# A two-attention vision layer: 32-bit operands in both attentions, the patch embedding and the second feed-forward product, the first head mixing folded into the keys

**Trace summary.** How to read it: one execution, slowest core, us unless ns; L and a number is a source line. 1 busy time by engine, 2 the same in 40 slices (tenths; PEclk the granted TensorE clock), 3 DMA queues, 4 the chain that set the end, 5 groups by cost and what they waited for, 6 DMA issues and landing times.

```text
span 343.0 us, 8797 instructions
## 1 busy us (share of the span) xinstructions
PE 267.8 (78%) x3565; PEld 227.8 (66%) x3565; DVE 263.8 (77%) x549; ACT 185.1 (54%) x369; POOL 134.8 (39%) x172
## 2 busy tenths in 40 slices
PE   0765868787979978997799699959994969688595
PEld 0562656686669767977697589759973958476373
DVE  5778867668889997999999979997989684557323
ACT  3455343953976575657747764776387446223110
POOL 5306123337174265426542654264516333442101
PEclk9968699999999996999999989998999896899699
DMA  7971001000100001000200010000000000000000
GB/s 250 388 162 46 0 3 47 2 2 2 49 0 2 5 0 60 2 2 2 60 0 3 2 59 2 3 0 13 2 3 4 13 2 0 11 2 2 11 2 12
DMA packets 4892, 10.55 MB, mean 31 GB/s; under 512 B 1204, under 2 KB 2324, under 8 KB 4852
## 3 DMA queue, kind: packets, MB, share of 16 engines
q1 hardware_dynamic: 4852, 10.00, 9.1%
HBM read 9.21 MB, written 0.79 MB: 29 GB/s over the span
## 4 chain that ended last, share of the span: by engine, by line
DVE 40%; PE 28%; issue 15%; ACT 7%; POOL 6%; DMA 3%; SPq 1%; DVEq 0%; ACTq 0%; POOLq 0%
PE a_psum L996 5%; DVE mkd_hi L797 5%; PE b_psum L960 5%; DVE zd L838 3%; DMA wqkv_f<-in_w_qkv 3%; PE a_psum L965 3%; DVE xn L673 2%; DVE mrow_max L806 2%; DVE e L811 2%; PE a_psum L955 2%; DVE kd_hi L717 2%; PE a_psum L957 2%; PE b_psum L1143 2%; PE a_psum L956 2%; DVE k_lo L659 2%
## 5 line engine op out<-in xcount | busy, mean ns | idle before, releaser
L322 POOL TENSOR_TENSOR ve<-mv,eps_c 128x1 f32<-128x1 f32 x32 | 6.1, 190 | 99.0 <-DVE mv L668 99.0
L365 POOL TENSOR_TENSOR mkd_lo<-mqk_lo,head_mask 96x768 f16<-96x768 f16 x16 | 28.6, 1810 | 40.0 <-DVE mqk_lo L659 40.0
L797 DVE TENSOR_TENSOR mkd_hi<-mqk_hi,head_mask 96x768 f16<-96x768 f16 x16 | 28.1, 1792 | 0.0
L996 PE MATMUL a_psum<-h1s_hi,wqkv_hi 128*128 128x128 f16 x96 | 21.8, 227 | 5.6 <-DVE h1s_rest L702 2.9
L337 POOL TENSOR_TENSOR p<-e,row_inv 128x768 f32<-128x768 f32 x8 | 12.8, 1594 | 27.0 <-DVE row_inv L752 27.0
L965 PE MATMUL b_psum<-wp_hi 128*128 128x384 f16 x85 | 23.1, 368 | 0.0
L996 PE MATMUL a_psum<-h1s_rest,wqkv_lo 128*128 128x128 f16 x96 | 21.9, 228 | 0.0
L996 PE MATMUL a_psum<-h1s_rest,wqkv_hi 128*128 128x128 f16 x96 | 21.8, 228 | 0.0
L996 PE MATMUL a_psum<-h1s_lo,wqkv_hi 128*128 128x128 f16 x96 | 21.8, 227 | 0.0
L996 PE MATMUL a_psum<-h1s_hi,wqkv_lo 128*128 128x128 f16 x96 | 21.8, 227 | 0.0
L955 PE MATMUL a_psum<-wp_hi,x_hi 128*128 128x192 f16 x48 | 14.6, 305 | 9.0 <-DVE wp_lo L643 9.0
(11 more groups left out here) (218 smaller groups left out, 1188.7 us busy)
## 6 DMA issues: line engine op xcount, KB each, us to landing
x_f<-in_x SPq DMA_DIRECT2D x8, 384.0 KB, 3.2
wqkv_f<-in_w_qkv SPq DMA_DIRECT2D x3, 768.0 KB, 8.5
w_f<-in_w_ff SPq DMA_DIRECT2D x1, 768.0 KB, 10.9
out_h<-res SPq DMA_DIRECT2D x8, 96.0 KB, 1.6
wp_f<-in_w_patch SPq DMA_DIRECT2D x1, 576.0 KB, 5.2
wo_f<-in_w_out SPq DMA_DIRECT2D x1, 576.0 KB, 9.7
w_f<-in_w_ff SPq DMA_DIRECT2D x1, 576.0 KB, 12.8
rows_b<-in_row_vectors SPq DMA_DIRECT2D x1, 486.0 KB, 7.2
```

Source lines behind the costliest of these rows:

```text
L365: last = nc.gpsimd.tensor_tensor(keep(mkd_lo[:, half]), repeated(mqk_lo, half), head_mask[:, :, :, :], ALU.mult)
L797: last = nc.vector.tensor_tensor(keep(mkd_hi[:, half]), repeated(mqk_hi, half), head_mask[:, :, :, :], ALU.mult)
L996: last = nc.tensor.matmul(ps, left, right, start=(n == 0), stop=(n == len(steps) - 1))
```

**Timings so far.**

| | value |
|---|---|
| median of 3 runs | 344.14 us (342.65 to 344.58) |
| the profiled execution's own time | 344.86 us |
| its span | 343.0 us |
| TensorE busy | 267.8 us, 78% of the span |
| VectorE busy | 263.8 us, 77% |
| ScalarE busy | 185.1 us, 54% |
| GpSimd busy | 134.8 us, 39% |
| granted TensorE clock, mean | 0.93 |

**Computes.**

```python
# token layer: 12 heads of 64
t = patches(x) @ w_patch + b_patch                 # 768 -> 192
q, k, v = split(layernorm(t, g1, beta1) @ w_qkv)   # 3 x 768
o = softmax(hd(q) @ hd(k).T * 64 ** -0.5) @ hd(v)
t = o @ w_out + b_out + t
t = gelu(layernorm(t, g2, beta2) @ w_ff1 + b_ff1) @ w_ff2 + b_ff2 + t
# second attention: 12 heads of 16, heads mixed before and after the softmax
q, k, v = split(norm(t) @ W_qkv)
s = einsum('bhnd,bhmd->bhnm', q * 16 ** -0.5, k)
a = softmax(einsum('bhnm,hg->bgnm', s, W_l) + b_l)
a = einsum('bhnm,hg->bgnm', a, W_w) + b_w
a = a + lamb * (3 * (a - eye) @ a + a)
t = t + (a @ v) @ W_proj + b_proj
# quantised product, 192 -> 192
y = clip(round(norm(t) / 0.02), -128, 127) @ weight_int8 * 0.0002 + bias
result = t + y
```

**Patch.** The queries, keys, values and probabilities of the first attention, the patches and the activations of the second feed-forward product stay 32-bit numbers and go through one matmul each instead of three 16-bit ones, so their high and low parts are no longer written. The block-diagonal tiles of keys and values go: a head's product reads and writes its own 64 rows and columns of the array, and the values are computed directly in the layout that the attention reads. In the second attention `mix1` goes; the keys are multiplied by the weights of the first mixing for each of the 12 output heads (`mkw`, on VectorE, ScalarE and GpSimd), and `mscores` gives the mixed scores at once. The values stage now follows the scores and the shift by the row maximum. `mvd` and `zu` go, and the 3 lambda factor is multiplied into the values before the first application. The input tile has two buffers. Outside these stages the order of the lists is as it was.

```diff
             def key_blocks(t, done, prev):
 
-                pool.wait_ge(S["mqk_lo_ready"], done)
-                freed(pool, S["s_done"][1], prev)
-                for half in range(2):
-                    last = nc.gpsimd.tensor_tensor(keep(mkd_lo[:, half]), repeated(mqk_lo, half), head_mask[:, :, :, :], ALU.mult)
-                last.then_inc(S["mkd_lo_ready"], 1)
+                pool.wait_ge(S["mk_ready"], done)
+                freed(pool, S["mixed_done"], prev)
+                keys, weights = keys_by_head(mk_f[:, :], 1, slice(H6, HEADS))
+                nc.gpsimd.tensor_tensor(mkw[0:HALF, 1, H6:HEADS, :], keys, weights, ALU.mult).then_inc(S["mkw_pool_ready"], 1)
 
...
             def v_share(t, done, prev):
 
                 pool.wait_ge(S["v_f_ready"], done)
-                freed(pool, S["zd_ready"], prev)
-                nc.gpsimd.tensor_tensor(v_part[:, :], flat(v_f[:, :, :]), lam_v[:, :], ALU.mult).then_inc(S["v_part_ready"], 1)
+                if t >= 2:
+                    pool.wait_ge(S["u_done"], t - 1)
+                    pool.wait_ge(S["zd_ready"], t - 1)
+                v = v_f[:, :, :, :].rearrange("p i a d -> p (i a d)")
+                nc.gpsimd.tensor_tensor(v_react[:, t % 2].rearrange("p i a d -> p (i a d)"), v, lam_u[:, :], ALU.mult).then_inc(S["v_react_ready"], 1)
+                nc.gpsimd.tensor_tensor(v_part[:, t % 2].rearrange("p i a d -> p (i a d)"), v, lam_v[:, :], ALU.mult).then_inc(S["v_part_ready"], 1)
...
-            def mqk_split(t, done, prev):
-                hi_part(S["mqk_done"], bank(b1_psum, 1, 4 * P)[0:HALF], S["s_done"][1], S["mqk_hi_ready"], flat(mqk_hi[:, :, :]),
-                        done, prev, WEIGHT_DOWN)
+            def key_blocks(t, done, prev):
+
+                hi_part(S["mv_done"], b1_psum[0:HALF, 1, 0:P], S["mkw_pool_ready"], S["mk_ready"], mk_f[:, :], done, prev)
+                if isinstance(prev, int) and prev == 0:
+                    act.wait_ge(mix_ready, 1)
+                freed(act, S["mixed_done"], prev)
+                for g in range(H6):
+                    last = nc.scalar.activation(mkw[0:HALF, 1, g, :], b1_psum[0:HALF, 1, 0:P], ACT.Identity, scale=wl_c[:, 1, g:g + 1])
+                last.then_inc(S["mkw_act_ready"], 1)
 
...
-            def q_split(t, done, prev, j):
-                lo_part(S["q_hi_ready"][j], S["q_lo_ready"][j], q_lo[:, HB * j:HB * (j + 1), :], three(bank(a1_psum, j, HB * P)),
-                        q_hi[:, HB * j:HB * (j + 1), :], done, WEIGHT_DOWN)
-
-            def k_split(t, done, prev):
-                lo_part(S["k_hi_ready"], S["k_lo_ready"], two(k_lo[:, :, :]), a1_both, two(k_hi[:, :, :]), done, WEIGHT_DOWN)
-
-            def k_blocks(t, done, prev):
-                dve.wait_ge(S["k_lo_ready"], done)
-                freed(dve, S["scores_done"], prev)
-                for hd in range(2):
-                    rows = slice(hd * DH, (hd + 1) * DH)
-                    for dense, blocks in ((k_hi, kd_hi), (k_lo, kd_lo)):
-                        last = nc.vector.tensor_copy(blocks[rows, :, :, hd, :].rearrange("p i a m -> p a i m"),
-                                                     dense[rows, :, :].rearrange("p a (i m) -> p a i m", m=TOKENS))
-                last.then_inc(S["kd_ready"], 1)
-
-            def v_split(t, done, prev):
-                lo_part(S["v_hi_ready"], S["v_lo_ready"], two(v_lo[:, :, :]), a1_both, two(v_hi[:, :, :]), done, WEIGHT_DOWN)
+            def q_copy(t, done, prev):
+                copied(S["q_done"][1], three(bank(a1_psum, 1, HB * P)), S["scores_done"], S["q_ready"][1], q_f[:, HB:PAIRS, :], done, prev, WEIGHT_DOWN)
+
+            def k_copy(t, done, prev):
+                copied(S["k_done"][1], three(bank(a1_psum, 1, HB * P)), S["scores_done"], S["k_ready"][1], k_f[:, HB:PAIRS, :], done, prev, WEIGHT_DOWN)
+
+            def v_copy(t, done, prev):
+                copied(S["v_done"][1], bank(a1_psum, 1, HB * P), S["o_done"][1], S["v_ready"][1], flat(v_f1[:, 1, :, :]), done, prev, WEIGHT_DOWN)
...
-            def mqk_split(t, done, prev):
-                lo_part(S["mqk_hi_ready"], S["mqk_lo_ready"], flat(mqk_lo[:, :, :]), bank(b1_psum, 1, 4 * P)[0:HALF],
-                        flat(mqk_hi[:, :, :]), done, WEIGHT_DOWN)
-
             def key_blocks(t, done, prev):
 
-                dve.wait_ge(S["mqk_hi_ready"], done)
-                freed(dve, S["s_done"][1], prev)
-                for half in range(2):
-                    last = nc.vector.tensor_tensor(keep(mkd_hi[:, half]), repeated(mqk_hi, half), head_mask[:, :, :, :], ALU.mult)
-                last.then_inc(S["mkd_hi_ready"], 1)
-
-            def s_split(t, done, prev, j):
-                lo_part(S["s_hi_ready"][j], S["s_lo_ready"][j], flat(s_lo[0:HALF, j, :, :]), bank(b1_psum, j, BANK)[0:HALF],
-                        flat(s_hi[0:HALF, j, :, :]), done)
+                dve.wait_ge(S["mqk_done"], done)
+                if isinstance(prev, int) and prev == 0:
+                    dve.wait_ge(mix_ready, 1)
+                freed(dve, S["mixed_done"], prev)
+                keys, weights = keys_by_head(b1_psum[0:HALF, 0, 0:P], 0, slice(0, HEADS))
+                nc.vector.tensor_tensor(mkw[0:HALF, 0, :, :], keys, weights, ALU.mult).then_inc(S["mkw_left_ready"], 1)
+                nc.vector.tensor_scalar(flat(mq_f[0:HALF, :, :]), b1_psum[0:HALF, 0, P:3 * P], WEIGHT_DOWN, None, ALU.mult).then_inc(S["mq_ready"], 1)
...
             def z_blocks(t, done, prev):
 
                 dve.wait_ge(S["u_done"], done)
-                nc.vector.tensor_tensor(flat(zu[:, :, :]), bank(b2_psum, 0, DIM), lam_u[:, :], ALU.mult).then_inc(S["zu_ready"], 1)
-                dve.wait_ge(S["zu_ready"], done)
                 dve.wait_ge(S["v_part_ready"], done)
                 freed(dve, S["c_done"], prev)
-                v_share = v_part[:, :].rearrange("p (a c) -> p a c", a=PAIRS)
-                for i in range(TILE_IMAGES):
-                    for hd in range(2):
-                        toks, cols = slice(i * TOKENS, (i + 1) * TOKENS), slice(hd * D2, (hd + 1) * D2)
-                        last = nc.vector.tensor_tensor(zd[hd * TOKENS:(hd + 1) * TOKENS, i, :, cols], zu[toks, :, cols], v_share[toks, :, cols], ALU.add)
+                for hd in range(2):
+                    rows = slice(hd * TOKENS, (hd + 1) * TOKENS)
+                    last = nc.vector.tensor_tensor(zd[rows, :, :, hd * D2:(hd + 1) * D2].rearrange("p i a d -> p (i a) d"),
+                                                   b2_psum[rows, 0, 0:DIM].rearrange("p (k d) -> p k d", d=D2),
+                                                   v_part[rows, t % 2].rearrange("p i a d -> p (i a) d"), ALU.add)
                 last.then_inc(S["zd_ready"], 1)
...
             def patch(t, done, prev):
-                weights_ready("wp", prev)
-                pe.wait_ge(S["x_lo_ready"], done)
-                freed(pe, S["shifted_ready"], prev)
+                if isinstance(prev, int) and prev == 0:
+                    pe.wait_ge(LOADED[0][0], 16)
+                pe.wait_ge(S["x_loaded"][t % 2], 16 * (t // 2 + 1))
+                freed(pe, S["v_ready"][0], prev)
+                freed(pe, S["v_ready"][1], prev)
                 for a in range(BLOCKS):
-                    last = product(bank(a1_psum, 0, DIM), x_hi[:, a, :], x_lo[:, a, :], wp_hi[:, a, :], wp_lo[:, a, :],
-                                   a == 0, a == BLOCKS - 1)
+                    last = fp32_product(bank(a1_psum, 0, DIM), x_f[:, t % 2, a, :], wp_f[:, a, :], a == 0, a == BLOCKS - 1)
                 last.then_inc(S["patch_done"], 1)
...
             def keys(t, done, prev):
                 weights_ready("wk", prev)
                 for j in range(2):
-                    pe.wait_ge(S["q_lo_ready"][j], done)
-                    last = qkv_block(1, j)
-                last.then_inc(S["k_done"], 1)
+                    pe.wait_ge(S["q_ready"][j], done)
+                    qkv_block(1, j).then_inc(S["k_done"][j], 1)
 
             def values(t, done, prev):
                 weights_ready("wv", prev)
-                pe.wait_ge(S["k_lo_ready"], done)
+
+                def of_head(w, block, hd):
+                    return w[:, block, 2, :].rearrange("p (a h d) -> p a h d", h=2, d=DH)[:, :, hd, :]
+
+                steps = ((h1_hi, wqkv_hi, 0), (h1_hi, wqkv_lo, 0), (h1_lo, wqkv_hi, 0), (h1_rest, wqkv_hi, 1), (h1_rest, wqkv_lo, 1))
+                pe.wait_ge(S["shifted_ready"], done)
+                for i in range(TILE_IMAGES):
+                    for n, (act_part, w, block) in enumerate(steps):
+                        for hd in range(2):
+                            last = nc.tensor.matmul(a1_psum[hd * TOKENS:(hd + 1) * TOKENS, i, 0:HB * P], act_part[:, i * TOKENS:(i + 1) * TOKENS],
+                                                    of_head(w, block, hd), start=(n == 0), stop=(n == len(steps) - 1))
+                    last.then_inc(S["v_done"][i], 1)
+
```

(125 more changed lines are left out.)

303 lines of the change are left out of this document (109 added, 194 removed).

**Effect.** Slower: a run takes 5.7% more time than it did.

The changed kernel is slower: 365.09 us median (359.83 to 371.9), 1.057 of the kernel before (95% interval 1.047 to 1.067), where 307 us had been forecast. Times are medians of all executions and ratios compare fast ones alone, which differ by up to 1.1%. The profiled execution took 359.83 us with a span of 358.1 us; it was the fastest one, so its trace shows 15 of the 21 us.

What follows compares the result with a forecast made beforehand. VectorE was taken to set the pace before, TensorE to bound after, at 30 us a cycle: 27 us less over seven cycles, start perhaps 7 sooner, tail about 3 less; 344 - 37 = 307 us, range 288 to 334.

Steps and rivals of the forecast that it cites:

- Values now wait some 2 us for the shift: First attention's values on TensorE: behind the scores they would wait some 2 us for VectorE's shift.
- The wait ahead of the last product: TensorE's 3.20 us wait ahead of the last product was to shrink; no new size was given.
- that without VectorE's 10 us TensorE would bound at a list of 27.5 us, so that a cycle takes 30: Mid-run cycle: VectorE's list falls from 31 to about 21.5 us, TensorE's issue rises from 26 to about 27.5; cycle 30.
- The amount freed: VectorE's list per cycle was to fall from 31 to about 21.5 us.
- TensorE's list was forecast to grow by 1.5 us a cycle: TensorE's issue per cycle was to rise from 26 to about 27.5 us.
- patch and second feed-forward product: 32-bit products of 192 columns on TensorE: each of these two was to cost 0.7 us more per cycle.
- attention: Attention products on TensorE, if the small 32-bit products overlap: 0.4 us more.
- scores: Score products on TensorE, if the small 32-bit products overlap: 0.4 us more.
- the folded mixed scores: Folding the mixing on TensorE was to save about 0.8 us if the small products overlap.
- the strongest rival: Small 32-bit products don't overlap on TensorE: cycle 36 us, kernel about 352 us; slower was given 0.09.
- The first softmax product: Start of the run: at 41.5 us before, perhaps 7 us sooner without block copies and low parts.
- the tail: End of the run: was to lose about 3 us.

**Why the prediction was wrong.**

**Main cause.** The change put the values product of the first attention behind the row maximum and the shift, which VectorE does. In the steady cycle TensorE finished the scores and then stood for 3.92 us, with the rest of its list behind the values, because VectorE first normalised and rounded another tile's data (about 2 us, with a wait for GpSimd in it) and then needed 1.95 us for maximum and shift. The granted clock through the values was 0.50, so they took 3.43 us instead of 1.75, and the feed-forward product behind them 2.69 instead of 2.1. VectorE meanwhile waited 3.51 us for the values before it could go on towards the last product. And in the place that the values left, a 1.45 us wait for the second layer norm lay open, 0.48 us before. With the values put back ahead of the scores and every 32-bit product kept, the kernel took 343.3 us instead of 365.1. With the values alone moved in the kernel before, together with their splits, that kernel took 1.127 of its time (392 us against 344). Both sides of the test name the place of the stage, not the operands.

Of the 58 us between the forecast of 307 us and the measured 365, the place of the values is 22. The other 36 remain with the values back in place, and they belong to the second step below.

**The step that failed first: "Values now wait some 2 us for the shift".** The stall was seen and priced at its own minimum, maximum plus shift; it measured 3.92 us. Three things were left out: that VectorE's list had another tile's rounding in front (moving the shift ahead of it cut the wait to 2.07 us and the kernel to 348.8 us), that the clock can fall behind such a wait (unused matmuls in it held the clock and took 7 us off), and that taking the filler out of its old place opens a wait there. The wait ahead of the last product did shrink, from 3.20 to 0.83 us, as forecast: the waits moved rather than vanished.

**The second step that failed: that without VectorE's 10 us TensorE would bound at a list of 27.5 us, so that a cycle takes 30.** The amount freed was right: VectorE's busy time fell by 78 us over eight tiles, 9.7 each, against 9.5 forecast. But with the values back in place, and the same freed work, the kernel took 343.3 us, 0.997 of before, with a mean cycle of 34.9 us against 33.5. The cycle has two stretches, cut at VectorE's `h` (the projected sum) and `xq` (the input of the last product). First the kernel before, then the one with the values back, which is shown in one of its 33.8 us cycles (stretch; us, busy and count of TensorE, weight loads, VectorE, ScalarE, GpSimd; granted clock; DMA):

```profile
187.96:197.17 9.21, 5.93 (x95) 5.27 (x92) 8.84 (x17) 6.68 (x15) 5.16 (x8) 1.00 0.01 2
197.17:221.84 24.67, 22.76 (x335) 20.66 (x336) 21.70 (x49) 14.75 (x32) 10.37 (x11) 0.93 0.07 22
```

```profile
184.72:193.14 8.42, 5.38 (x77) 4.63 (x74) 7.24 (x13) 4.08 (x7) 4.07 (x8) 0.80 0.00 1
193.14:218.53 25.39, 24.61 (x361) 20.66 (x362) 13.91 (x37) 11.65 (x31) 6.55 (x9) 1.00 0.02 6
```

In the first, from the projected sum on, VectorE runs a chain of kept instructions: 8.42 us now, 9.21 before. In the second, 7.8 us of VectorE's work went, the masked-key products (3.7 us in this cycle) among them, but TensorE had been busy for 22.76 of 24.67 us there beside it. All that could be won was 1.9 us of its waits and some 1.4 us of half clock in the patch product, and TensorE's longer list took both: it is now busy for 24.61 of 25.39 us. An engine that is busy for 77% was taken for the one that alone sets the pace, next to another with 78%. Over the whole cycle TensorE is busy for 30.0 us, 1.3 of them from the lower clock, where 27.5 had been forecast, and waits for 3.8, where 2.5 had been left. Leaving out 1.37 us of TensorE's work in the second stretch took 2.7% off the kernel, so TensorE's list does count in it. But the late cycles of that kernel, 34.1 us, were not shorter than 33.8, as the patch product ran at half clock in each of them (3.6 us against 2.1); with the values back alone the cycles in which it did so took 35.2 and 35.6. Why the lower clock falls on the patch product in some cycles and on the feed-forward product in others is not shown.

**What held, and what only came out even.** TensorE's list was forecast to grow by 1.5 us a cycle. Read at full clock from the traces: patch and second feed-forward product 2.0 us against 1.5 each (0.7 more had been forecast for each, 0.5 it is), attention 1.68 against 1.04 (0.4 forecast), scores 0.87 against 1.13 (0.4 more had been forecast), and 2.74 for the folded mixed scores against 1.40 + 1.93 for scores and mixing before (0.6 less, 0.8 forecast). The first application, 1.50 against 0.82, was no term of the forecast. Together that is about 1.5: a right total, with terms off in both directions, so in part luck. The small products do overlap in the array, so the strongest rival, that they would not, was wrong: with the values back in place, twenty values products of 64 array columns took 1.75 us, two starting together, and ten of the full width took 1.64 before, one after another. The Trainium skill (TensorE: Matmul & The Clock Gate, Part 3: Packing small matmuls) says that matmuls at different tile positions of the array run concurrently; the trace agrees with those 1.75 us. But the savings (mixing, scores) stand in the stretch where VectorE's chain rules, and most of the additions (patch, attention, application, mixed scores: 3.2 us) in the one where TensorE is full: equal sums on paper, not in the cycle. The first softmax product came 9.0 us sooner (32.52 against 41.49), 6.8 with the values back in place, where 7 had been forecast; the tail, forecast 3 us shorter, was 2.6 us longer.

**The rival in the prediction**, that the small 32-bit products would not overlap, gave the other side 352 us for a reason that the trace refutes. That the kernel got slower, as the rival had it, says nothing for it: the cause was a wait that the prediction had at half its length and without what it does to the clock and to the place left.

**What to carry to other kernels.**

When a stage is moved, price both places: what it will wait for where it goes, counted from the other engine's list and not only from the instruction that it needs, and what it covered where it stood. Work freed on an engine is worth something only in the stretch whose last wait it ends; cut the cycle at its waits and sum each stretch before summing the cycle. And a wait of a few us ahead of TensorE work is dearer than its length if the granted clock behind it is at the lower level.

**What the runs showed of the hardware.**

TensorE's stretches at the lower clock lay behind waits and moved costs by over 1 us either way. Six 32-bit products of 192 columns took 2.1 us at granted clock 1.0. In the changed kernel, behind a wait of 3.92 us, the clock was 0.50 through the next 3.4 us; with 20 unused matmuls in the wait it stayed at 1.0. The length of one wait did not tell which products ran slowly: with the values back in place, behind the same wait of 2.06 us, the six took 3.45 us in one cycle and 2.12 in another, and in the latter the six behind the next wait, 2.83 us, took 3.83 (the six at 119.32 are the second feed-forward product, those behind 124.26 the patch product):

```profile
119.06 0.42 PE L866 MATMUL b_psum<-ident,xc 128*96 128x128 f32 x2 [2.06 <-DVE xc L751]
119.32 2.12 PE L840 MATMUL a_psum<-w_f,gl 128*128 128x192 f32 x12
124.26 0.33 PE L1092 MATMUL b_psum<-fw,xq 96*128 96x192 f16 x2 [2.83 <-DVE xq L756]
```

The Trainium skill (TensorE: Matmul & The Clock Gate, Part 1: The HAM clock gate) says that the clock follows how busy the array has been of late; the trace agrees, as in the 5.6 us before the slow values TensorE was busy for 1.67.

A 32-bit matmul of 192 columns started 0.33 us after the one before, a 16-bit one of the same size 0.082 us, a factor of 4. The Trainium skill (FP8 and Floating Point Precision, TensorE Precision Notes) has four passes through the array for a true 32-bit product, and the factor agrees. Against three 16-bit products the 32-bit one so costs a third more of TensorE's time, and it saves the two splits on the other engines.

The size of a small 32-bit product said little of its cost: the 24 of the first application, 64 rows and columns by 16 moving columns, took 1.50 us, and the 24 of the scores, as wide and high but by 64 moving columns, 0.87. Why the smaller ones take longer stays open.
